# A perceiver block on one core: narrower waits, two more banks, and a first stage that starts on part of its weights

## The chip, the cores and the metric

The kernel runs on one core of one Trainium2 chip. The metric is the device time in microseconds of one execution. A profiled execution has besides a span, from the first to the last instruction recorded by the profiler. TensorE (PE) multiplies into eight PSUM banks of 128 x 512 fp32; VectorE (DVE), ScalarE (ACT) and GpSimd (POOL) work on vectors; SyncE (SP) issues almost all DMA.

## The reference

The input `x` is 256 x 256, the context 4096 x 192. Three sublayers are each added to `x` after a normalisation without weights:

```python
# 1: cross attention, 8 heads of 64
ctx = concatenate([context, prompt @ w_prompt, x @ w_img])   # 4096 + 64 + 256 = 4416 keys
q, k, v = x @ w_q, ctx @ w_k, ctx @ w_v
out = softmax(q k^T / 8) v @ w_out + b_out
# 2: causal self attention, 16 heads, low-rank projections folded into one matrix each, rotary
# 3: base SwiGLU MLP plus the best 2 of 8 expert SwiGLU MLPs, weighted by the router
```

All arrays are fp32. The results have to be near the fp32 reference.

## The kernel before

**Precision.** A product whose operands must be exact is split: each operand is a high part (`...h`, a ScalarE copy to the fp32r type) and a low part (`...l`, the difference, by VectorE or GpSimd), and three or so products of parts are summed in PSUM. The context (192 rows) is kept as `c1h`, `c1l` (its first 128 rows, high and low) and `cr` (the other 64 rows: high parts on one half of the partitions, low parts on the other). The weights of keys and values are loaded raw into `wraw` and split into `wk1h, wk1l, wkrh, wkrl` and `wv1h, wv1l, wvrh, wvrl`.

**First stage.** The 4416 keys are nine chunks of 512 (the last, chunk 8, has 320 and consists of prompt and image context). After the query products (L1215, into banks 7 and 6, `PV` and `DEN`) TensorE goes over the chunks c = 0 to 8, and in each makes

- `keys(0, c)` (L1271): five products into one bank, the keys of head pair 0. ScalarE copies them to the high part `ks` (`keys_hi`, L668, semaphore khi), VectorE makes the low part (`keys_lo`, L907, klo)
- `values(0, c)` (L1251, L1258): sixteen plus four products into two banks, the values of heads 0 to 3; ScalarE copies each bank out to `v` (`values_out`, L662, semaphore vp_out)
- `looks(0, c, ...)` (L1281): four products of the queries with the keys' high part, into four banks. VectorE takes each row's maximum (`look_max`, L913, pr_max)

ScalarE's `context_hi` (L639, L643) and GpSimd (L550 for `c1l`, L556 for `cr`) prepare the context one chunk ahead; for chunk 0 VectorE does GpSimd's part (L888, L893). Before chunk 7's keys `last_context` (L1227) makes chunk 8's context in banks 7 and 6.

**Banks.** A list `ring` holds bank numbers. `takes(what, release, count)` takes its first bank, appends it again, and notes which semaphore and count sets it free; `bank_free` makes TensorE wait for that of the bank's previous use. In the first stage the ring is banks 0 to 5, and a chunk takes seven.

**Folds.** TensorE then folds the second sublayer's low-rank matrices: `fold(0)` to `fold(4)` (L1304, L1308), `spread_max(0)` (L1290, the maxima of pair 0 on all partitions, copied by ScalarE to `mb`), and transposes in `fold(5)` to `fold(9)` (L1315). ScalarE copies each out (L693 to `wdt_s`, L699 to `weff_q`, `weff_k`, `weff_v`; semaphore fold_out). `wdt_s` lay over the bytes of `mb`.

**Attention.** Four pairs of heads p = 0 to 3, nine steps g each. A step makes the keys of pair p + 1 for one chunk, in pairs 1 and 2 also values of heads 4 to 7, `scores` for two units of two key tiles (L1361), looks for p + 1, and `attend` (L1376), products of exponentials with `v` that add up in bank 7 over the whole pair. VectorE subtracts the maximum (L957, into the ring buffers `ering`), ScalarE takes exponentials (L715, or L711 from the bank), GpSimd sums them (L572, L576). At a pair's end `sums_out(p)` (L729) copies bank 7 to `pvs` (semaphore pv_out), and the first `attend` of the next pair waits for it. On each engine the order is that of the code; no scheduler changes it.

Of the kernel before, what the change touches and what calls it, by code (L numbers as in the profile page):

```python
# [21 lines left out]
P = 128  # L22
# [109 lines left out]
def perceiver(nc, x, ctxT, promptT, w_prompt, w_img, w_q, w_k, w_v, w_out, b_out, wdT, ups, w_c,  # L132
              gate_w, base_wgu, base_wd, exp_wgu, exp_wd, rope, out):
    with ExitStack() as stack:
# [49 lines left out]
        ering = [at(f"ering{i}", [P, 2, 2, T], F32) for i in range(RING - 1)] + [ering_last]  # L184
        mb_at = base + top[0]
# [3 lines left out]
        den = at("den", [P, 512], F32)  # L189
        pvs = at("pvs", [P, T], F32)  # L190
        rden = at("rden", [P, T], F32)
        diag_at = base + top[0]
        esum = [at("esum", [P, 2, 2, T], F32), esum_odd]
# [22 lines left out]
        assert ering_at + 3 * 8 * C * 4 <= diag_at  # L216
# [9 lines left out]
        wraw = staged("wraw", [P, 4, 512])  # L226
# [90 lines left out]
        whi, wlo = sem("whi"), sem("wlo")  # L317
        chi, c1lo, c1lo8, crlo = sem("chi"), sem("c1lo"), sem("c1lo8"), sem("crlo")
# [87 lines left out]
        def hi_lo(p, lo, hi):  # L406

            if lo >= N_CTX:
                return ks8[:, p % 2, 0, lo - N_CTX:hi - N_CTX], ks8[:, p % 2, 1, lo - N_CTX:hi - N_CTX]
            return ks[:, 0, lo:hi], ks[:, 1, lo:hi]  # L410

# [57 lines left out]
        def _(sp):  # L469
# [129 lines left out]
        def _(act):  # L599
# [19 lines left out]
            def weights_hi(i):  # L619

                act.wait_ge((kw_in, vw_in)[i], 16)
                for k, w in enumerate(((wk1h, wkrh), (wv1h, wvrh))[i]):
                    act.activation(w[:, :], wraw[:, 2 * i + k, :], ACT.Copy).then_inc(whi, 1)
# [22 lines left out]
            weights_hi(0)  # L646
            context_hi(0)
            weights_hi(1)
# [41 lines left out]
            for i in range(5):  # L690
# [4 lines left out]

            for i, dst in enumerate((weff["q"][:, 0, :], weff["q"][:, 1, :], weff["k"][:, 0, :], weff["k"][:, 1, :],
# [3 lines left out]
            mb_copy(0)  # L700
# [30 lines left out]
            for p in range(PAIRS):  # L731
                for g in range(NCH):
                    u = p * NU + 2 * g
                    if p + 1 < PAIRS:
                        keys_hi(p + 1, next_chunk(g))
# [4 lines left out]
                    if g == 1 and p:  # L740
                        sums_out(p - 1)
# [95 lines left out]
        def _(dve):  # L837
# [34 lines left out]
            def weights_lo(i):  # L872
                for k, (w, h) in enumerate((((wk1l, wk1h), (wkrl, wkrh)), ((wv1l, wv1h), (wvrl, wvrh)))[i]):
                    dve.wait_ge(whi, 2 * i + k + 1)
                    dve.tensor_tensor(w[:, :], wraw[:, 2 * i + k, :], h[:, :].bitcast(F32), ALU.subtract).then_inc(wlo, 1)
# [22 lines left out]
            weights_lo(0)  # L898
            context_lo(0)
            weights_lo(1)  # L900
# [285 lines left out]
        def _(pe):  # L1186
# [33 lines left out]
            def last_context():  # L1220

                pe.wait_ge(ql_ready, 2)
# [14 lines left out]
            def values(half, c):  # L1237
# [4 lines left out]
                for g in pair:  # L1242
                    a, b = VG[g]
                    ps = bank_free("values", half, g)
                    terms = ((c1h, wv1h), (c1h, wv1l), (c1l, wv1h), (cr, wvrh), (cr, wvrl))[:5 if whole else 4]
                    for jt in range(a, b):
                        r = rows_of(jt)
                        keys = slice(jt * P, jt * P + r)
                        o = ps[0:r, (jt - a) * 256:(jt - a) * 256 + 256]
                        for t, (s, w) in enumerate(terms):  # L1250
                            ins = mm(o, s[:, keys], w[:, cols], start=(t == 0 and (whole or jt == a)), stop=(t == 4))  # L1251
                    if whole:
                        ins.then_inc(vp_done, 1)
# [9 lines left out]
            def keys(p, c):  # L1263
# [54 lines left out]
            pe.wait_ge(wlo, 2)  # L1318
            for c in range(NCH):
                if c == NCH - 2:  # L1320
                    last_context()
                pe.wait_ge(*((crlo_v, 1 + c // (NCH - 1)) if c in (0, NCH - 1) else (crlo, c)))
                if c < NCH - 1:
                    pe.wait_ge(c1lo, c + 1)
                else:
                    pe.wait_ge(c1lo8, 1)
                keys(0, c)
                if c == 0:
                    pe.wait_ge(wlo, 4)
# [12 lines left out]
            pe.wait_ge(fold_out, 10)  # L1342
# [337 lines left out]
```

## Time and profile before

| | us |
|---|---|
| median of 3 runs (lowest, highest) | 428.28 (428.02, 428.38) |
| profiled execution | 428.54 |
| its span | 426.5 |
| TensorE busy | 411.5 (96%) |
| VectorE busy | 323.1 (76%) |
| ScalarE busy | 240.2 (56%) |
| GpSimd busy | 177.1 (42%) |

The busy shares are averages over the first stage (to about 54 us), folds (to 62), attention (to 274), self attention, and the MLPs. The time of the profiled execution contains about 2 us outside the span. Idle time matters only on the engine that the others wait for at that place.

### The profile page before, as it was taken

The page shows a single profiled execution, that of the slowest core. Times are in us where ns is not written, and L with a number is a line of the kernel's source. Part 1 is how long each engine was busy: PE and PEld are TensorE (multiplying, and loading weights), DVE is VectorE, ACT ScalarE, POOL GpSimd, SP SyncE. Part 2 cuts the span into 40 slices and gives each one's busy share as a digit, 9 for nine tenths or more (in the row PEclk, how much of TensorE's full clock was granted, in tenths as well). Part 3 has the DMA queues.
Part 4 walks back from the last instruction along what each step waited for, and adds up shares of the span by engine and source line. Part 5 has one row for each costly group of instructions (what it writes and reads, how often), then busy time and mean ns, then how long its engine had stood idle before and what let it go on. Part 6 is the DMA issues. An engine that isn't in the chain of part 4 may idle for free.

```text
span 426.5 us, 9098 instructions
## 1 busy us (share of the span) xinstructions
PE 411.5 (96%) x3601; PEld 334.8 (78%) x3601; DVE 323.1 (76%) x599; ACT 240.2 (56%) x460; POOL 177.1 (42%) x110
## 2 busy tenths in 40 slices
PE   8899999999999999999999899999899999999997
PEld 7677766767677887877665666677789999999997
DVE  4687628888967869658999668548458899998883
ACT  4775465445555454454445656535557857777650
POOL 1556004888755665736888678804100000000000
PEclk9999999999999999999999999999999999999999
DMA  7964000000000000010000000399202636560000
GB/s 238 251 203 134 0 2 2 2 0 2 2 2 2 1 2 2 0 43 10 2 2 0 2 2 2 132 317 366 70 2 83 217 121 211 211 210 2 2 2 25
DMA packets 18938, 30.64 MB, mean 72 GB/s; under 512 B 2448, under 2 KB 14992, under 8 KB 18896
## 3 DMA queue, kind: packets, MB, share of 16 engines
q1 hardware_dynamic: 18768, 29.79, 21.5%
q8 instruction: 29, 0.48, 0.5%
q0 software_dynamic: 128, 0.26, 0.3%
q14 instruction: 13, 0.11, 0.1%
HBM read 29.79 MB, written 0.26 MB: 70 GB/s over the span
## 4 chain that ended last, share of the span: by engine, by line
PE 89%; DVE 4%; ACT 3%; DMA 2%; issue 1%; SPq 0%; DVEq 0%
PE bank L1376 14%; PE bank L1361 12%; PE bank L1271 11%; PE bank L1251 8%; PE bank L1604 6%; PE bank L1609 6%; PE bank L1605 6%; PE bank L1281 4%; PE bank L1627 3%; PE bank L1626 3%; PE bank L1629 3%; PE bank L1258 2%; PE bank L1468 2%; DMA wraw<-w_k 2%; ACT v L662 1%
## 5 line engine op out<-in xcount | busy, mean ns | idle before, releaser
L913 DVE TENSOR_REDUCE mx<-bank 128x1 f32<-128x512 f32 (+1 forms) x144 | 87.6, 659 | 21.9 <-PE bank L1281 21.7
L957 DVE TENSOR_TENSOR ering<-bank,mb 128x512 f32<-128x512 f32 (+1 forms) x128 | 79.4, 664 | 21.7 <-PE bank L1361 17.0
L715 ACT ACTIVATE ering<-ering 128x512 f32<-128x512 f32 (+1 forms) x128 | 74.1, 613 | 22.2 <-DVE ering L957 22.1
L576 POOL TENSOR_TENSOR esum<-esum,ering 128x1024 f32<-128x1024 f32 (+1 forms) x32 | 74.4, 2324 | 15.4 <-ACT ering L715 12.8
L576 POOL TENSOR_TENSOR esum_odd<-esum_odd,ering 128x1024 f32<-128x1024 f32 (+1 forms) x26 | 61.0, 2348 | 26.3 <-ACT ering L715 24.9
L1376 PE MATMUL bank<-ering,v 128*64 128x256 f32 (+1 forms) x560 | 69.1, 386 | 2.0 <-ACT pvs L729 2.0
L1361 PE MATMUL bank<-qh,ks 64*128 64x256 f32 (+1 forms) x560 | 63.4, 286 | 0.9 <-DVE ering L957 0.8
L668 ACT ACTIVATE ks<-bank 128x512 fp32r<-128x512 f32 (+1 forms) x36 | 20.7, 576 | 69.2 <-PE bank L1271 69.2
L1376 PEld LDWEIGHTS bank<-ering,v 128*64 128x64 f32 (+1 forms) x560 | 37.3, 136 | 25.1 <-issue 5.4
L1361 PEld LDWEIGHTS bank<-qh,ks 64*128 64x128 f32 (+1 forms) x560 | 48.0, 184 | 9.3 <-issue 7.9
L1604 PE MATMUL bank<-xh,gu_l 128*128 128x256 f32 x180 | 47.2, 284 | 0.0
L1605 PE MATMUL bank<-xh,gu_h 128*128 128x256 f32 x180 | 47.1, 283 | 0.0
L1361 PE MATMUL bank<-ql,ks 64*128 64x256 f32 x280 | 39.7, 278 | 0.0
L1609 PE MATMUL bank<-xl,gu_h 128*128 128x256 f32 x180 | 36.4, 284 | 0.0
L1604 PEld LDWEIGHTS bank<-xh,gu_l 128*128 128x128 f32 x180 | 34.5, 192 | 0.1
L1605 PEld LDWEIGHTS bank<-xh,gu_h 128*128 128x128 f32 x180 | 34.5, 192 | 0.0
L907 DVE TENSOR_TENSOR ks<-bank,ks 128x512 fp32r<-128x512 f32 (+1 forms) x36 | 24.0, 666 | 13.8 <-ACT ks L668 13.6
L810 ACT ACTIVATE hid_h<-hid 128x256 fp32r<-128x256 f32 (+1 forms) x54 | 22.3, 413 | 16.1 <-DVE hid L1126 11.1
L1626 PE MATMUL bank<-wd_h,hid_h 128*128 128x256 f32 x108 | 30.1, 283 | 0.0
L1627 PE MATMUL bank<-wd_l,hid_h 128*128 128x256 f32 x108 | 30.1, 283 | 0.0
L1281 PE MATMUL bank<-ks,qh 64*128 64x512 f32 (+1 forms) x144 | 29.4, 427 | 0.2 <-ACT v L662 0.2
L662 ACT ACTIVATE v<-bank 128x512 f32<-128x512 f32 (+1 forms) x36 | 19.1, 582 | 17.0 <-PE bank L1258 16.3
(218 smaller groups left out, 878.5 us busy)
## 6 DMA issues: line engine op xcount, KB each, us to landing
wgu<-exp_wgu SPq DMA_DIRECT2D x8, 1408.0 KB, 6.3
wd<-exp_wd SPq DMA_DIRECT2D x8, 640.0 KB, 7.3
wdt_s<-wdT SPq DMA_DIRECT2D x3, 1024.0 KB, 9.1
raw<-ctxT SPq DMA_DIRECT2D x3, 512.0 KB, 5.6
wgu<-base_wgu SPq DMA_DIRECT2D x1, 1408.0 KB, 6.5
wd<-exp_wd SPq DMA_DIRECT2D x16, 64.0 KB, 7.5
raw<-ctxT SPq DMA_DIRECT2D x6, 128.0 KB, 6.2
wd<-base_wd SPq DMA_DIRECT2D x1, 640.0 KB, 9.3
```

The source lines that it names most:

```text
L576: pool.tensor_tensor(acc_e, acc_e, ering[n % RING][0:r, :, part, :], ALU.add).then_inc(summed, 1)
L715: act.activation(e, e, ACT.Exp, scale=XD ** -0.5).then_inc(e_ready, 1)
L913: dve.tensor_reduce(mx[:, k, c:c + 1], bank_at["look", p, c, k][:, 0:keys_of(c)], AX_X, ALU.max).then_inc(pr_max, 1)
L957: dve.tensor_tensor(ering[u % RING][0:r, h, 0:n, :], bank_at["scores", u, h][0:r, 0:n * T].rearrange("p (n t) -> p n t", n=n), top_of, ALU ...
L1271: ins = mm(ps[:, 0:w], s[:, cols], m[:, chunk], start=(t == 0), stop=(t == len(terms) - 1))
L1281: mm(to[h][:, 0:w], qh[head(h), p, qt * P:(qt + 1) * P], high[head(h)], start=True, stop=True).then_inc(pr_done, 1)
L1361: ins = mm(to[h][0:r, t * T:(t + 1) * T], k[head(h)], q[head(h), p, :], start=(i == 0 and u not in DIRECT), stop=(i == 2))
L1376: ins = mm(PV[64 * h:64 * h + 64, 0:T], v[0:r, jt, d0:d0 + XD], ering[u % RING][0:r, h, t, :], start=(jt == 0), stop=(jt == JT - 1))
L1604: mm(o, parts[ct][1], xh[:, ct, :], start=(ct == 0), stop=False)
L1605: mm(o, parts[ct][0], xh[:, ct, :], start=False, stop=False)
L1609: ins = mm(o, parts[ct][0], xl[:, ct, :], start=False, stop=(ct == CC - 1))
L1626: mm(o, hh, wh, start=(i == 0), stop=False)
```

## The change

It has five parts, all in the first stage, the folds and the copies of a pair's sums.

1. The key weights are loaded in two pieces (128 columns, those of pair 0, then 384), and so are the value weights (256 and 256). ScalarE and VectorE split the first pieces before, and the later ones in chunks 1 and 3, and 2 and 4. `wraw` moves to the bytes of the keys' low part of chunks 4 to 7.
2. In chunk 0 each product waits for its own operand and not for all. The order of terms changes, and `values` goes over the terms outside and the tiles inside.
3. The ring gets bank 7 from chunk 2 and bank 6 from chunk 4 until `last_context`, which then waits for their last uses.
4. The table of the exponential is loaded before the folds' copies, `mb` has bytes of its own and is copied before the `weff` copies, and TensorE no longer waits for all ten fold copies.
5. `sums_out` stands first in step 1 of a pair.

```diff
@@ memory @@
+        den = at("den", [P, 512], F32)
+        pvs = at("pvs", [P, T], F32)
+        rden = at("rden", [P, T], F32)
+        esum = [at("esum", [P, 2, 2, T], F32), esum_odd]
         mb_at = base + top[0]
         mb = at("mb", [P, 2, 512], F32R)
...
-        assert ering_at + 3 * 8 * C * 4 <= diag_at
+        assert ering_at + 3 * 8 * C * 4 <= mb_at
...
-        wraw = staged("wraw", [P, 4, 512])
+        wraw = at("wraw", [P, 4, 512], F32, ks_at + 2 * N_CTX * 4 - 4 * 512 * 4)
@@ banks @@
         for c in range(NCH):
+            if c in (2, 4):
+                b = 7 if c == 2 else 6
+                ring.append(b)
+                last_use[b] = (ql_ready, c // 2)
+            if c == NCH - 2:
+                ring.remove(6)
+                ring.remove(7)
+                queries_out = last_use[6], last_use[7]
@@ SyncE @@
-            sp.dma_start(wraw[:, 0:2, :], w_k).then_inc(kw_in, 16)
+            sp.dma_start(wraw[:, 0:2, 0:P], w_k[:, :, 0:P]).then_inc(kw_in, 16)
             context_in(0)
-            sp.dma_start(wraw[:, 2:4, :], w_v).then_inc(vw_in, 16)
+            sp.dma_start(wraw[:, 2:4, 0:256], w_v[:, :, 0:256]).then_inc(vw_in, 16)
             sp.wait_ge(kw_in, 16)
             context_in(1)
+            sp.dma_start(wraw[:, 0:2, P:512], w_k[:, :, P:512]).then_inc(kw_later, 16)
+            sp.dma_start(wraw[:, 2:4, 256:512], w_v[:, :, 256:512]).then_inc(vw_later, 16)
@@ ScalarE, chunks @@
                 if c:
                     keys_hi(0, c)
+                if c in (1, 3):
+                    weights_hi(c // 2, True)
                 values_out(0, 2 * c)
                 values_out(0, 2 * c + 1)
 
+            load_table(ACT.Exp)
...
+            mb_copy(0)
...
                 act.activation(dst, bank_at["fold", 5 + i][:, :], ACT.Copy).then_inc(fold_out, 1)
-            mb_copy(0)
@@ ScalarE, pairs @@
                     u = p * NU + 2 * g
+                    if g == 1 and p:
+                        sums_out(p - 1)
                     if p + 1 < PAIRS:
                         keys_hi(p + 1, next_chunk(g))
                     if u:
                         exp_unit(u - 1)
                     if g == 0 and p:
                         mb_copy(p)
-                    if g == 1 and p:
-                        sums_out(p - 1)
@@ VectorE @@
+                if c in (4, 6):
+                    dve.wait_ge(wlo, c + 2)
                 keys_lo(0, c)
...
+                if c in (2, 4):
+                    weights_lo(c // 2 - 1, True)
@@ TensorE @@
-                pe.wait_ge(ql_ready, 2)
+                for used in queries_out:
+                    pe.wait_ge(*used)
...
+                to = [bank_free("values", half, g) for g in pair]
+                terms = ((c1h, wv1h), (c1l, wv1h), (cr, wvrh), (c1h, wv1l), (cr, wvrl))
+                for t, (s, w) in enumerate(terms):
+                    if half == 0 and c == 0:
+                        pe.wait_ge(*((whi, 3), (whi, 3), (whi, 4), (wlo, 3), (wlo, 4))[t])
+                    if t == 4 and not whole:
+                        continue
+                    for g, ps in zip(pair, to):
...
-                terms = ((wk1h, c1h), (wk1h, c1l), (wk1l, c1h), (wkrh, cr), (wkrl, cr))
+                terms = ((wk1h, c1h), (wk1l, c1h), (wk1h, c1l), (wkrh, cr), (wkrl, cr))
                 for t, (s, m) in enumerate(terms):
+                    if p == 0 and c == 0:
+                        pe.wait_ge(*((chi, 1), (wlo, 1), (c1lo, 1), (crlo_v, 1), (wlo, 2))[t])
...
-            pe.wait_ge(wlo, 2)
...
-                if c == 0:
-                    pe.wait_ge(wlo, 4)
...
-            pe.wait_ge(fold_out, 10)
+            pe.wait_ge(wlo, 8)
```

Where the banks change the order of waits, TensorE's instructions show it. This is the place at the keys of chunk 3, in the program before: the last looks of chunk 2 (L1281, `pr_max` is a maximum taken, `klo` a key's low part made), then the keys (L1271) and the first value product.

```order
L1281 MATMUL bank5<-ks_49,qh_55 128x512 [waits pr_max,khi]
L1281 MATMUL bank0<-ks_49,qh_55 128x512
L1281 MATMUL bank1<-ks_49,qh_55 128x512 [waits klo,pr_max,khi]
L1281 MATMUL bank2<-ks_49,qh_55 128x512
L1271 MATMUL bank3<-c1h_51,wk1h_59 128x512 [waits vp_out,c1lo,crlo]
```

The same place in the changed program (looks L1315, keys L1305):

```order
L1315 MATMUL bank5<-ks_49,qh_55 128x512 [waits pr_max,khi]
L1315 MATMUL bank0<-ks_49,qh_55 128x512
L1315 MATMUL bank1<-ks_49,qh_55 128x512 [waits ql_ready,pr_max,khi]
L1315 MATMUL bank7<-ks_49,qh_55 128x512
L1305 MATMUL bank2<-c1h_51,wk1h_59 128x512 [waits klo,c1lo,crlo]
```

The fourth look goes to bank 7, and the keys take bank 2, whose last use is chunk 2's keys (klo), instead of bank 3 with chunk 2's values (vp_out).

ScalarE at the folds, before: the copies out of the fold banks, then `mb`, then the first key copy of pair 1 and the table load that its first exponential needs.

```order
L662 ACTIVATE v<-bank 64x256 [waits c1lo,crlo,vp_done]
L693 ACTIVATE wdt_s<-bank 128x512 [waits fold_done] x5
L699 ACTIVATE weff_q<-bank 128x512 [waits fold_done] x2
L699 ACTIVATE weff_k<-bank 128x512 [waits fold_done] x2
L699 ACTIVATE weff_v<-bank 128x512 [waits fold_done]
L676 ACTIVATE mb<-bank 128x512 [waits mb_done]
L668 ACTIVATE ks_54<-bank 128x320 [waits kp_done]
L715 ACT_TABLE_LOAD
```

And in the changed program:

```order
L680 ACTIVATE v<-bank 64x256 [waits c1lo,crlo,vp_done]
L624 ACT_TABLE_LOAD
L624 ACTIVATE spare<-epst 128x1
L714 ACTIVATE wdt_s<-bank 128x512 [waits fold_done] x5
L694 ACTIVATE mb<-bank 128x512 [waits mb_done]
L721 ACTIVATE weff_q<-bank 128x512 [waits fold_done] x2
L721 ACTIVATE weff_k<-bank 128x512 [waits fold_done] x2
L721 ACTIVATE weff_v<-bank 128x512 [waits fold_done]
L686 ACTIVATE ks_54<-bank 128x320 [waits kp_done]
```

The table load moved ahead of all copies, and `mb` ahead of the three `weff` rows.

ScalarE at the beginning of pair 1, before: `mb` of the pair, exponentials of its unit 0, then step 1 with keys, exponentials of unit 1, the sums `pvs` and exponentials of unit 2.

```order
L676 ACTIVATE mb<-bank 128x512 [waits mb_done]
L715 ACTIVATE ering_79<-ering_79 128x512 [waits mid_ready] x2
L668 ACTIVATE ks<-bank 128x512 [waits kp_done]
L715 ACTIVATE ering_58<-ering_58 128x512 [waits mid_ready] x2
L729 ACTIVATE pvs<-bank 128x256 [waits pv_done]
L715 ACTIVATE ering_76<-ering_76 128x512 [waits mid_ready] x2
```

And in the changed program:

```order
L694 ACTIVATE mb<-bank 128x512 [waits mb_done]
L736 ACTIVATE ering_79<-ering_79 128x512 [waits mid_ready] x2
L750 ACTIVATE pvs<-bank 128x256 [waits pv_done]
L686 ACTIVATE ks<-bank 128x512 [waits kp_done]
L736 ACTIVATE ering_58<-ering_58 128x512 [waits mid_ready] x2
L736 ACTIVATE ering_76<-ering_76 128x512 [waits mid_ready] x2
```

The copy `pvs` moved ahead of the keys' copy and of one unit's exponentials.

## Rows read from the trace of the kernel before

**Rows 1.** The page: the chain by engine, and GB/s in 40 slices.

```profile
PE 89%; DVE 4%; ACT 3%; DMA 2%; issue 1%; SPq 0%; DVEq 0%
...
GB/s 238 251 203 134 0 2 2 2 0 2 2 2 2 1 2 2 0 43 10 2 2 0 2 2 2 132 317 366 70 2 83 217 121 211 211 210 2 2 2 25
```

**Rows 2.** Who TensorE waited for, 0 to 62 us: total, times, longest.

```profile
PE bank L1271 <- ACT v L662: 2.2, 7, 0.3
PE bank L1271 <- DVE cr L893: 1.2, 1, 1.2
```

**Rows 3.** The same view, 62 to 275 us.

```profile
PE bank L1376 <- ACT pvs L729: 2.0, 2, 1.1
PE bank L1271 <- ACT weff_v L699: 1.0, 1, 1.0
```

**Rows 4.** The chain in order of time, at the start: start, length, what.

```profile
1.65 6.80 DMA wraw<-w_k
...
11.06 0.42 DVE cr L893
...
12.02 1.41 PE bank L1271 x5
```

**Rows 5.** Instructions in order of time, 0 to 36 us: start, length, instruction, idle before.

```profile
7.07 3.74 PE L1215 MATMUL bank<-xnT,wq 128*128 128x256 f32 x16
...
9.53 0.61 ACT L639 ACTIVATE c1h<-raw 128x512 fp32r<-128x512 f32 x1
...
10.17 0.84 ACT L643 ACTIVATE cr<-raw 64x256 fp32r<-64x256 f32 x2
...
16.91 0.63 ACT L639 ACTIVATE c1h<-raw 128x512 fp32r<-128x512 f32 x1
```

**Rows 6.** The last load of chunk 0's context: its issue and time to landing.

```profile
L478 SPq DMA_DIRECT2D raw<-ctxT x1: 586/586/586, 3.2 to 3.2; - x1
DMA to landing us min/median/max: 6.2/6.2/6.2
```

**Rows 7.** Instructions in order of time, chunks 5 and 6.

```profile
38.52 1.09 ACT L662 ACTIVATE v<-bank 128x512 f32<-128x512 f32 x2 [1.56 <-PE bank L1258]
38.75 2.48 DVE L913 TENSOR_REDUCE mx<-bank 128x1 f32<-128x512 f32 x4 [1.07 <-PE bank L1281]
39.26 0.47 PE L1271 MATMUL bank<-c1h,wk1h 128*128 128x512 f32 x1 [0.31 <-ACT v L662]
...
41.64 1.52 POOL L556 TENSOR_TENSOR cr<-raw,cr 64x256 fp32r<-64x256 f32 x2
```

**Rows 8.** The chain, from the keys of chunk 6 to the extra context product.

```profile
39.26 1.40 PE bank L1271 x5
...
43.47 2.75 PE bank L1227 x16
```

**Rows 9.** The chain, chunk 8's values and pair 1's first keys.

```profile
51.65 1.77 PE bank L1251 x15
...
62.31 0.98 PE bank L1271 x5
```

**Rows 10.** Instructions in order of time, folds and first exponentials.

```profile
58.95 2.37 PE L1315 MATMUL bank<-ident,wdt_s 128*128 128x128 f32 x20
...
62.01 0.65 ACT L676 ACTIVATE mb<-bank 128x512 fp32r<-128x512 f32 x1
...
63.77 1.28 ACT L715 ACT_TABLE_LOAD   x1
...
65.06 1.20 ACT L715 ACTIVATE ering<-ering 128x512 f32<-128x512 f32 x2
```

**Rows 11.** Instructions in order of time, the beginning of pair 1.

```profile
115.02 1.23 ACT L715 ACTIVATE ering<-ering 128x512 f32<-128x512 f32 x2 [0.76 <-DVE ering L957]
...
118.60 1.14 ACT L715 ACTIVATE ering<-ering 128x512 f32<-128x512 f32 x2
...
120.16 1.95 PE L1376 MATMUL bank<-ering,v 128*64 128x256 f32 x16 [0.90 <-ACT pvs L729]
```

**Rows 12.** The same view, the beginning of pair 3.

```profile
240.40 1.95 PE L1376 MATMUL bank<-ering,v 128*64 128x256 f32 x16 [1.07 <-ACT pvs L729]
```

More of the change, by code:

```diff
@@ L225, in perceiver @@
         xn0 = staged("xn0", [P, TT, C])
-        wraw = staged("wraw", [P, 4, 512])
+        wraw = at("wraw", [P, 4, 512], F32, ks_at + 2 * N_CTX * 4 - 4 * 512 * 4)
+        assert stage[0] <= ks_at + N_CTX * 4
         wimg = at("wimg", [P, CC, D_CTX], F32, v_at + 8 * 2 * CHUNK * 4)
@@ L410, in hi_lo, with weight_columns @@
             return ks[:, 0, lo:hi], ks[:, 1, lo:hi]
+        def weight_columns(i, later):
+            first = (P, 4 * XD)[i]
+            return slice(first, 512) if later else slice(0, first)
         def head(h):
@@ L617, in _, with weights_hi @@
             xt_copy(0, 1, xnT0)
-            def weights_hi(i):
-                act.wait_ge((kw_in, vw_in)[i], 16)
+            def weights_hi(i, later):
+                act.wait_ge(((kw_in, vw_in), (kw_later, vw_later))[later][i], 16)
+                cols = weight_columns(i, later)
                 for k, w in enumerate(((wk1h, wkrh), (wv1h, wvrh))[i]):
-                    act.activation(w[:, :], wraw[:, 2 * i + k, :], ACT.Copy).then_inc(whi, 1)
+                    act.activation(w[:, cols], wraw[:, 2 * i + k, cols], ACT.Copy).then_inc(whi, 1)
             def queries_hi(i):
@@ L644, in context_hi @@
                 ins.then_inc(chi, 1)
-            weights_hi(0)
+            weights_hi(0, False)
             context_hi(0)
-            weights_hi(1)
+            weights_hi(1, False)
             queries_hi(0)
@@ L871, in _, with weights_lo @@
             layernorm(0, xs, xn0)
-            def weights_lo(i):
+            def weights_lo(i, later):
+                cols = weight_columns(i, later)
                 for k, (w, h) in enumerate((((wk1l, wk1h), (wkrl, wkrh)), ((wv1l, wv1h), (wvrl, wvrh)))[i]):
-                    dve.wait_ge(whi, 2 * i + k + 1)
-                    dve.tensor_tensor(w[:, :], wraw[:, 2 * i + k, :], h[:, :].bitcast(F32), ALU.subtract).then_inc(wlo, 1)
+                    dve.wait_ge(whi, 4 * later + 2 * i + k + 1)
+                    dve.tensor_tensor(w[:, cols], wraw[:, 2 * i + k, cols], h[:, cols].bitcast(F32), ALU.subtract).then_inc(wlo, 1)
             def queries_lo(i):
@@ L896, in context_lo @@
                     dve.tensor_tensor(c1l[:, cols], PV[:, 0:w], c1h[:, cols].bitcast(F32), ALU.subtract).then_inc(c1lo8, 1)
[L898 removed]
+            weights_lo(0, False)
             context_lo(0)
[L900 removed]
+            weights_lo(1, False)
             def keys_lo(p, c):
@@ L1241, in values @@
                 whole = len(rest_parts(c)) == 1
[L1242 to L1253, printed above, removed]
+                to = [bank_free("values", half, g) for g in pair]
[6 more added lines that the diff above has]
+                    for g, ps in zip(pair, to):
+                        a, b = VG[g]
+                        for jt in range(a, b):
+                            r = rows_of(jt)
+                            keys = slice(jt * P, jt * P + r)
+                            ins = mm(ps[0:r, (jt - a) * 256:(jt - a) * 256 + 256], s[:, keys], w[:, cols],
+                                     start=(t == 0 and jt == a), stop=(t == 4 and jt == b - 1))
+                        if t == 4:
+                            ins.then_inc(vp_done, 1)
                 if not whole:
@@ L1321, in _ @@
                     last_context()
-                pe.wait_ge(*((crlo_v, 1 + c // (NCH - 1)) if c in (0, NCH - 1) else (crlo, c)))
-                if c < NCH - 1:
+                if c == NCH - 1:
+                    pe.wait_ge(crlo_v, 2)
+                    pe.wait_ge(c1lo8, 1)
+                elif c:
+                    pe.wait_ge(crlo, c)
                     pe.wait_ge(c1lo, c + 1)
-                else:
-                    pe.wait_ge(c1lo8, 1)
                 keys(0, c)
-                if c == 0:
-                    pe.wait_ge(wlo, 4)
                 values(0, c)
```

6 lines of the change are left out of this document (1 added, 5 removed).

## The prediction

> **What bounds the kernel now.** I read the page first, then who waited for whom on TensorE, then the chain of waits, and last the instructions in order of time at the four places where TensorE stands still. The page says that 89% of the chain that ended last is TensorE's own work [rows 1], so only its idle gaps, and the few steps of other engines in the chain, can be won. The waits show the gaps: 1.2 us once, behind VectorE's cr, and 2.2 us in seven pieces of 0.3, behind ScalarE's copy of the values, in the first stage [rows 2]; 2.0 us in two pieces behind the copy pvs and 1.0 us behind weff_v in the attention stage [rows 3]. The change touches each. The question at each is what is late next.
>
> **Start (chunk 0).** Before, the chain begins with the 512 KB load of the key weights, landing at 1.65 + 6.80 = 8.45, and leads over ScalarE and VectorE's wk1l, wkrl, c1l and cr to the first key product at 12.02 [rows 4]. The query products begin at 7.07 and last 3.74 us, to 10.81 [rows 5]; what releases them is untouched. TensorE stands for 1.21 us.
> After, only 128 of 512 columns of the key weights are loaded and split first, and each product waits for its own operand. Suppose first that no load lands earlier. The weights land at 8.45; two copies of a quarter of the columns take less than the 0.42 us each of the smaller cr copies [rows 5], so ScalarE is free by 9.3. Chunk 0's last piece lands at 3.2 + 6.2 = 9.4 [rows 6]. Then c1h to 10.0 and the cr pair to 10.9 (0.61 and 0.84 us, [rows 5]), VectorE's cr pair (0.42 each, [rows 4]) to 11.75. TensorE's first product starts at 10.81; the fourth, which needs cr, is due three products later, at 11.6 (1.41 us for five, [rows 4]). With the semaphore's way 0.3 us are lost: gain 0.9. If the 384 KB less ahead of chunk 0 make it land 0.3 us earlier or more, nothing is waited for: gain 1.2. I take **1.1**.
> Moved work: the late columns cost two more copies and two more subtractions in each of two later chunks, of 384 and then 256 columns; by the full width's 0.61 us [rows 5], some 1.0 and 0.7 us on ScalarE in chunks 1 and 3, and as much on VectorE in chunks 2 and 4. ScalarE idles 1.56 us ahead of each v copy, VectorE 1.07 us ahead of its maxima [rows 7], so they fit. Without this cover VectorE would hand back a key bank late, and a chunk would lose up to 1 us. SP issues two more loads ahead of chunk 2's context, but stops waiting for the key weights sooner.
>
> **Banks (chunks 3 to 7).** From keys to the next work on TensorE a chunk takes 43.47 - 39.26 = 4.21 us [rows 8]; with 0.31 idle behind the v copy, since the next keys take the bank of the values just written, the period is 4.52 [rows 7]. With bank 7 from chunk 2 and bank 6 from chunk 4, the keys of chunks 3 to 6 wait for an older klo, an older maximum or the queries, all long done. Keys 1 and 2 still wait for the copy.
> What is late next is GpSimd: after the values of a chunk end (ScalarE's v at 38.52) its cr pair ends at 41.64 + 1.52 = 43.16 [rows 7]. The keys two chunks on can start 0.1 us later, 4.74 after the v copy's start. TensorE alone has the next keys 39.26 - 0.31 - 38.52 = 0.43 after that start, and those after them at 0.43 + 4.21 = 4.64. The v copy starts 4.21 - 0.43 = 3.78 after its own chunk's keys, so two chunks take 8.5 us instead of 8.4, a period of 4.25.
> Then the extra context product, which writes banks 6 and 7. It started freely at 43.47 [rows 8]; now it waits for chunk 6's first v copy, since bank 6 holds those values, and 0.3 is given back. From the start of keys 2 to it: before 4 x 4.52 + 4.21 = 22.29, after 2 x 8.5 + 4.52 = 21.52. Gain **0.75**. With no GpSimd limit it is 1.0; with each chunk held by VectorE's late weights 0.3.
>
> **Folds.** The last fold transpose ends at 58.95 + 2.37 = 61.32 [rows 10], but the keys of pair 1 start at 62.31, after weff_v [rows 9]. The wait for all ten fold copies is gone; the one in its place, for the weights' low parts, is met long before. The mb copy (0.65) now stands ahead of the weff copies and not behind them, where it ran to 62.66 [rows 10]; the sum of the six is the same, so ScalarE is free when keys end at 62.3, and its copy of them, VectorE's split and subtraction follow 0.99 us earlier.
> The table load of 1.28 us moves behind the last v copy, ahead of the first fold copy. It delays that by less than its length, and the copies are needed only by the transposes that start at 58.95 [rows 10]. Chunk 8's values are now written term by term over both groups, so its first group is complete after 14 of its 15 products rather than 10: 4 x 0.12 later (1.77 for 15, [rows 9]), and fold 0 takes its bank. Part of it is hidden, I take 0.15 off, with 0 and 0.5 as its ends. Term **0.84**, ends 0.5 and 1.0.
> On the load the row shows 1.28 us, with the exponential at 65.06 right behind it [rows 10]. The Trainium skill (ScalarE: Activation LUTs, What ACT_TABLE_LOAD costs) counts a drain too, 2.66 us in all. By that figure, an estimate, the fold copies run late until mb, and this term would be near 0.4. The trace disagrees: no drain stands between the load and the exponential.
>
> **Sums of a pair (pairs 1 and 3).** TensorE's products with v in a new pair overwrite bank 7, so they wait for pvs. Before, ScalarE makes it behind the keys' copy and an exponential, and TensorE is idle for 0.90 us until 120.16 [rows 11] and 1.07 us until 240.40 [rows 12]. Now the copy comes first. Its source, the last product of the pair before, is complete by the time of the exponential at 115.02, which lasts 1.23 us, so it runs at 116.3 in ScalarE's idle time and delays neither keys nor exponential. TensorE starts at 119.26. Its products for the third tile need the exponential that ends at 118.60 + 1.14 = 119.74, and two tiles take 1.95 / 2 us [rows 11], so it meets no new wait; pair 3 has the same form. Gain 0.90 + 1.07 = **1.97**. GpSimd's sums of exponentials don't start earlier, so it could become the bound in pair 3: the low end is 1.0.
>
> **Sum.** 1.1 + 0.75 + 0.84 + 1.97 = 4.66 us. Behind each place everything is released relative to TensorE. The profiled execution took 428.54 (span 426.5): 428.54 - 4.66 = 423.88. The median of the runs lies 0.26 below that execution. Forecast **423.6 us**, 1.1% faster.
>
> **Rivals.**
> *Only part arrives (0.27).* All terms at their low ends, 0.9, 0.3, 0.5 and 1.0, are 2.7: 425.6. For it: in the first stage three engines have less than 1.6 us to spare in a chunk, and they all get more to do. Against: each gap has one named releaser, which is moved.
> *Chunk 2's context is late (0.06).* Its c1h ran at 16.91 with no idle time ahead [rows 5], and is wanted 1.1 us earlier. SP issues it earlier too, but if the weights' shorter rows hold the DMA engines, TensorE waits for it and the start's term is lost: 424.7. The Trainium skill (DMA: Bandwidth & Descriptors, Bandwidth) speaks for this, as it wants 1 MiB in a load.
> *Slower (0.03).* The same mechanism, severe. The first slice moves 238 GB/s [rows 1]; the 1 MB of weights takes 4.4 us of that. If chunk 2's context came 4.7 us too late the sum would be cancelled, from 5.5 us on it is slower; at 105 GB/s for the weights that is reached, and 6.5 us would give 430.1. No row of the first stage has so low a rate over so long.
> *The gaps come back elsewhere (0.04).* They turn into waits of the next stage, as at the extra context product: 428.3. Against: behind folds and pairs there is no engine that [rows 3] shows TensorE waiting for as long.
>
> **How the numbers follow.** The forecast has 0.60, and its own range is 423.0 (1.2, 1.0, 1.0 and 1.97 give 5.2) to 424.6. With the two next cases the range is **422.8 to 425.8**; it leaves out about 0.15. A measurement can tell 0.2%, 0.9 us, from no change. Faster 0.93, within 0.2% 0.04, slower 0.03.
>
> **What would show it.** First key product at about 10.8; keys of chunks 3 to 6 with no wait behind v, a period near 4.25; the extra context product behind v; pair 1's keys straight behind the last transposes; no wait behind pvs. A first product after 11.5, a wait for raw in chunk 2, or a new wait for GpSimd or an exponential after 120 and 240 would make it wrong.

## The result, and the profile after

The changed kernel takes **425.2 us** (median of 8 executions, 424.64 to 426.63), the kernel before 428.15 beside it; the ratio is 0.9936 [0.9919, 0.9954]. On another chip it came out at 0.9938 [0.9916, 0.9960]. That is 2.7 to 2.95 us faster, inside the range, but 1.7 us short of the forecast gain of 4.66. In three of the eight executions TensorE's granted clock averaged 0.995 to 0.996 of full speed, and they took 426.26 to 426.63; the other five, at 0.999 to 1.000 ("full clock" below), took 424.64 to 425.22. The profiled execution took 425.22, at full clock, with a span of 423.2 us against 426.5.

The page, where the lines that answer to [rows 1] are the last two:

```profile
span 423.2 us, 9127 instructions
...
PE 86%; DVE 5%; DMA 3%; ACT 2%; POOL 1%; SPq 1%; issue 1%; DVEq 0%; POOLq 0%
...
GB/s 224 248 245 115 0 2 2 2 2 0 2 2 1 2 2 2 2 51 1 2 2 0 3 0 2 170 319 370 35 0 119 209 97 213 213 212 1 2 2 25
```

TensorE's share of the chain fell from 89% to 86%, and VectorE's and DMA's rose: new waits have come into the path. Who TensorE waited for, 0 to 62 us (answers to [rows 2]; total, times, longest):

```profile
PE bank L1315 <- ACT ks L686: 0.7, 1, 0.7
PE bank L1305 <- ACT v L680: 0.6, 2, 0.3
PE bank L1305 <- DVE ks L929: 0.6, 1, 0.6
PE bank L1305 <- POOL cr L573: 0.5, 2, 0.3
PE bank L1315 <- DVE ks L929: 0.3, 1, 0.3
```

The two groups of before (3.4 us) are gone but for 0.6, and 2.1 us of waits for other producers stand in their place. From 62 to 275 us (answers to [rows 3]) pvs and weff_v are gone and nothing took their place; what is left stood there before too:

```profile
PE bank L1324 <- DVE m L939: 1.0, 1, 1.0
PE bank L1393 <- DVE ering L984: 0.8, 2, 0.7
PE bank L1315 <- ACT v L680: 0.2, 1, 0.2
```

So the attention stage gave what it promised, and the first stage is where the gain was lost. The keys of chunks 0, 1, 2, 4 and 6, and the extra context product (the last row answers to [rows 8], the one of chunk 6 to [rows 7]):

```profile
10.43 0.58 PE L1305 MATMUL bank<-c1h,wk1h 128*128 128x512 f32 x1
15.06 0.47 PE L1305 MATMUL bank<-c1h,wk1h 128*128 128x512 f32 x1 [0.31 <-ACT v L680]
21.20 0.50 PE L1305 MATMUL bank<-c1h,wk1h 128*128 128x512 f32 x1 [0.34 <-POOL cr L573]
...
30.16 0.47 PE L1305 MATMUL bank<-c1h,wk1h 128*128 128x512 f32 x1 [0.56 <-DVE ks L929]
...
38.73 0.51 PE L1305 MATMUL bank<-c1h,wk1h 128*128 128x512 f32 x1 [0.19 <-POOL cr L573]
43.18 0.66 PE L1255 MATMUL bank<-prm,wprm 128*128 128x64 f32 x4 [0.22 <-ACT v L680]
```

The first keys come 1.6 us sooner than the 12.02 of [rows 4], chunk 1's too (15.06 for 16.68). Chunk 2's come at 21.20, where the kernel before had 21.19: between these two executions all of it is lost within chunk 1. The chain in order of time says to whom:

```profile
10.03 7.46 DMA raw<-ctxT
...
17.51 0.64 ACT c1h L657
...
18.22 1.28 POOL c1l L567
...
20.42 0.73 POOL cr L573
...
21.20 1.45 PE bank L1305 x5
...
25.26 2.47 DVE mx L935 x4
27.73 0.68 DVE wk1l L897
28.41 1.01 DVE wkrl L897
29.41 0.61 DVE ks L929
```

Two new things are on the path: the last piece of chunk 2's context, issued at 10.03 behind the two later weight loads and landing at 17.49, and VectorE's late low parts wk1l and wkrl, which put off the low part of chunk 3's keys, whose bank chunk 4's keys want. Here chunk 2's c1h stood idle 2.11 us for its load; in [rows 5] it ran at 16.91 with no wait.

From the folds on, the instructions in order of time (answers to [rows 10]):

```profile
53.99 1.28 ACT L624 ACT_TABLE_LOAD   x1
...
59.17 0.60 ACT L694 ACTIVATE mb<-bank 128x512 fp32r<-128x512 f32 x1
...
61.09 0.39 PE L1305 MATMUL bank<-c1h,wk1h 128*128 128x320 f32 x1
...
61.57 0.64 ACT L721 ACTIVATE weff_v<-bank 128x512 f32<-128x512 f32 x1
```

and the beginning of pair 1 (answers to [rows 11]; pair 3 reads the same, with its first product at 237.10 instead of the 240.40 of [rows 12]):

```profile
113.81 1.23 ACT L736 ACTIVATE ering<-ering 128x512 f32<-128x512 f32 x2 [0.76 <-DVE ering L984]
114.94 0.37 ACT L750 ACTIVATE pvs<-bank 128x256 f32<-128x256 f32 x1
...
117.97 1.95 PE L1408 MATMUL bank<-ering,v 128*64 128x256 f32 x16
```

Keys of pair 1 start before weff_v is copied; pvs is made straight behind the exponential, and the products with v have no idle time.

Cut at four marks, the 3.3 us between the two spans are:

| stretch | before | after | difference |
|---|---|---|---|
| to the keys of chunk 2 | 21.19 | 21.20 | 0.0 |
| from there to the extra context product | 22.2 | 21.98 | -0.2 |
| from there to the keys of pair 1 (62.31, 61.09) | 18.9 | 17.9 | -1.0 |
| from there to the end | 364.2 | 362.1 | -2.1 |

(The extra product's first instruction starts at 43.40 before; the chain's 43.47 in [rows 8] is the same work.)

### The profile page after: what moved, and what is told of

Same layout as the page of the kernel before. It is cut to its first block, busy times and chain, and to the rows that moved or that the text cites. A ratio compares the mean times of both kernels' runs of the same rounds, so it can differ in the third digit from the quotient of the medians.

```text
span 423.2 us, 9127 instructions
## 1 busy us (share of the span) xinstructions
PE 411.2 (97%) x3601; PEld 334.7 (79%) x3601; DVE 324.3 (77%) x603; ACT 240.8 (57%) x465; POOL 177.6 (42%) x110
## 4 chain that ended last, share of the span: by engine, by line
PE 86%; DVE 5%; DMA 3%; ACT 2%; POOL 1%; SPq 1%; issue 1%; DVEq 0%; POOLq 0%
PE bank L1408 14%; PE bank L1393 12%; PE bank L1305 10%; PE bank L1282 6%; PE bank L1636 6%; PE bank L1641 6%; PE bank L1637 6%; PE bank L1315 4%; PE bank L1659 3%; PE bank L1658 3%; PE bank L1661 3%; DMA raw<-ctxT 2%; PE bank L1500 2%; PE bank L1290 1%; DVE mx L935 1%
## 5 line engine op out<-in xcount | busy, mean ns | idle before, releaser
L1315 PE MATMUL bank<-ks,qh 64*128 64x512 f32 (+1 forms) x144 | 29.8, 430 | 1.2 <-ACT ks L686 0.7
L1641 PEld LDWEIGHTS bank<-xl,gu_h 128*128 128x128 f32 x180 | 28.1, 192 | 0.1
```

Of the source, the lines that this page charges most:

```text
L1315: mm(to[h][:, 0:w], qh[head(h), p, qt * P:(qt + 1) * P], high[head(h)], start=True, stop=True).then_inc(pr_done, 1)
L1641: ins = mm(o, parts[ct][0], xl[:, ct, :], start=False, stop=(ct == CC - 1))
```

## The experiments

Each was timed beside the kernel before on the same chip; the ratios are to that kernel. Theory A: the first stage's gain is lost because chunk 2's context comes late behind the later weight loads. Theory B: it comes late because the weights' rows are short. Theory C: VectorE's late low parts hold the key banks. The first four runs also ask if the single terms are real.

**pvs_alone**: the kernel before with only the copy moved.

```diff
                     u = p * NU + 2 * g
+                    if g == 1 and p:
+                        sums_out(p - 1)
...
-                    if g == 1 and p:
-                        sums_out(p - 1)
```

> The kernel before with part 5 alone: the copy pvs first in step 1 of a pair. My theory (the gains of pairs and folds arrived whole, and what the first stage won was lost within it) expects the waits of 0.90 and 1.07 us to go and nothing to come in their place: 426.2 us, 1.97 less than before. The rival (part of it turns into new waits behind GpSimd or exponentials) expects 1.0 less or smaller, 427.2 or more, with a new wait in pair 1 or 3.

426.75 us, 0.9961 [0.9948, 0.9973]: 1.7 us, span 424.0, no wait for pvs left. As expected.

**folds_alone**: only the earlier table load, mb ahead of the weff copies, and no wait for the ten fold copies.

```diff
+            load_table(ACT.Exp)
...
+            mb_copy(0)
...
-            mb_copy(0)
...
-            pe.wait_ge(fold_out, 10)
```

> The kernel before with part 4 alone: the table of the exponential loaded ahead of the fold copies, mb with bytes of its own and copied before the weff copies, and no wait of TensorE for all ten copies. My theory expects the first unit's exponentials of pair 0 about 0.8 to 1.0 us earlier, 427.3 us. The rival (the chain there is ScalarE's copies and not TensorE's wait, so that it only moves from weff_v to the next key copy) expects 0.4 us or less, 427.8 or more.

427.18 us, 0.9975 [0.9961, 0.9989]: 1.1 us. As expected.

**banks_alone**: only the two banks.

```diff
+            if c in (2, 4):
+                b = 7 if c == 2 else 6
+                ring.append(b)
...
```

> The kernel before with part 3 alone: banks 7 and 6 in the ring from chunks 2 and 4. No weights are split late here. My theory (in the changed kernel VectorE's late splits of the weights held a key bank for 0.56 us and GpSimd slowed beside them) expects a period near 4.25 us in chunks 3 to 6, the extra context product 0.7 us earlier than before (42.7 instead of 43.4), 427.4 us. The rival (the two banks give little by themselves, since GpSimd or VectorE's maxima bind) expects the extra product 0.3 us earlier at most, 427.9 us.

427.37 us, 0.9969 [0.9957, 0.9981]: 1.3 us, with 0.8 as the interval's near end. Keys 2, 3, 4, 5 and 6 and the extra product:

```profile
22.18 0.47 PE L1281 MATMUL bank<-c1h,wk1h 128*128 128x512 f32 x1 [0.31 <-ACT v L671]
26.33 0.50 PE L1281 MATMUL bank<-c1h,wk1h 128*128 128x512 f32 x1
30.67 0.50 PE L1281 MATMUL bank<-c1h,wk1h 128*128 128x512 f32 x1
34.83 0.50 PE L1281 MATMUL bank<-c1h,wk1h 128*128 128x512 f32 x1
39.15 0.50 PE L1281 MATMUL bank<-c1h,wk1h 128*128 128x512 f32 x1
43.60 0.66 PE L1237 MATMUL bank<-prm,wprm 128*128 128x64 f32 x4 [0.22 <-ACT v L671]
```

and what the weight load of keys 4 waited for (PEld loads the operand that a product holds still):

```profile
30.66 0.19 PEld L1281 LDWEIGHTS bank<-c1h,wk1h 128*128 128x128 f32 x1 [0.54 <-POOL cr L565]
```

Two chunks take 8.49 us, and the stretch 21.42: the forecast had 8.5 and 21.52. GpSimd's cr is what is late next, as forecast. The term is right by itself. In the changed kernel the stretch took 21.98, and the 0.56 us more are as long as the wait of keys 4 for VectorE.

**whole_weights**: the changed kernel without the split loads and late parts.

```diff
-            sp.dma_start(wraw[:, 0:2, 0:P], w_k[:, :, 0:P]).then_inc(kw_in, 16)
+            sp.dma_start(wraw[:, 0:2, :], w_k).then_inc(kw_in, 16)
...
-                if c in (2, 4):
-                    weights_lo(c // 2 - 1, True)
```

> The changed kernel with its part 1 undone: the weights of keys and values are loaded whole and split whole, as before; the waits per operand, the banks, the folds and pvs stay. My theory expects the keys of chunk 0 later than in the changed kernel (11.0 to 11.4 instead of 10.4 us), but the keys of chunk 2 at the same 21.2 or up to 0.5 us earlier, since chunk 2's context lands at about 16.4 and not at 17.5, and from there on no late splits: extra context product near 42.5 us instead of 43.2, whole time 424.5 us, 0.7 faster than the changed kernel. The rival (splitting the weights pays, and something else eats the banks' gain) expects 425.2 us or more.

424.3 us (423.19 to 426.52), 0.9896 [0.9874, 0.9917]: faster than the changed kernel by 1.7 us by the two ratios (0.0040 x 428), but its interval ends at 0.9917, where the changed kernel's two begin at 0.9919 and 0.9916, and by the medians at full clock (424.12 beside 428.48, 424.87 beside 428.15) it is 1.1 us. So as they were placed the split weights probably cost more than they bring. The products' own waits are kept in this kernel, and in its profiled execution the first keys start at 10.21 and not at the expected 11.0 to 11.4: they can come that early without the split. That execution is the longest of the six and the only one with a mean granted clock under 0.999 (0.995). Its keys 2 come at 22.94 and its extra product at 44.36, not at the expected 42.5; some 1.5 us of that is the clock, which was halved in chunk 1 (shown in the last section).

**changed_again**: the changed kernel on the chip of the next three.

> The changed kernel once more, unaltered, so that the next kernels stand beside it on one chip. It stood at 0.9936 [0.9919, 0.9954] of the kernel before, some 2.8 us faster; the kernel with whole weight loads and all the other parts stood at 0.9896. If the difference between them is the cost of the split weights, this one comes out near 0.994 again (425.5 us beside 428.3). If it was the draw of when the first loads land, it can come out anywhere from 0.989 to 0.994, and its first key product anywhere from 10.2 to 12.0 us.

424.89 us, 0.9938 [0.9916, 0.9960], its first keys at 10.34 and chunk 2's at 21.39: the late chunk 2 was not a draw of that first execution. Its five executions at full clock have a median of 424.33, the other two took 426.69 and 426.80.

**context_first**: the later weight loads go behind chunk 2's context, the late parts one chunk later.

```diff
             context_in(1)
-            sp.dma_start(wraw[:, 0:2, P:512], w_k[:, :, P:512]).then_inc(kw_later, 16)
-            sp.dma_start(wraw[:, 2:4, 256:512], w_v[:, :, 256:512]).then_inc(vw_later, 16)
             sp.wait_ge(raw_in[0], 48)
             context_in(2)
+            sp.dma_start(wraw[:, 0:2, P:512], w_k[:, :, P:512]).then_inc(kw_later, 16)
+            sp.dma_start(wraw[:, 2:4, 256:512], w_v[:, :, 256:512]).then_inc(vw_later, 16)
...
-                if c in (1, 3):
-                    weights_hi(c // 2, True)
+                if c in (2, 3):
+                    weights_hi(c - 2, True)
...
-                if c in (2, 4):
-                    weights_lo(c // 2 - 1, True)
+                if c in (3, 4):
+                    weights_lo(c - 3, True)
```

> The changed kernel with the later weight loads issued behind chunk 2's context instead of ahead of it, ScalarE's late high parts in chunks 2 and 3 and VectorE's late low parts in chunks 3 and 4. Theory A (the order of the loads and the late splits cost what the start won): chunk 2's context lands by 16.5 instead of 17.5, keys 2 start at 20.2 instead of 21.2, and 0.3 to 1.0 us come off the changed kernel, so 424.5 to 425.2 us where it has 425.5. Theory B (the rows of the weight loads are short and hold the DMA engines in any order): chunk 2's context is as late as before, no gain, 425.5. Theory C (VectorE's late low parts set the pace): keys 2 start earlier, but the delay turns up at the chunks behind the low parts, now 3 and 4, and 0.3 us or less is left of the gain.

**423.01 us** (422.99 to 423.04), 0.9888 [0.9874, 0.9903]: 1.9 us under the changed kernel by the medians, 1.3 by those at full clock (424.33), more than theory A's 1.0 either way, and with context_first_spread the fastest of all. It does not stand clear of whole_weights (0.9896). c1h of chunk 2, keys 2, 3 and 4, and the extra product:

```profile
15.14 0.63 ACT L657 ACTIVATE c1h<-raw 128x512 fp32r<-128x512 f32 x1
...
19.43 0.47 PE L1305 MATMUL bank<-c1h,wk1h 128*128 128x512 f32 x1 [0.31 <-ACT v L680]
23.55 0.50 PE L1305 MATMUL bank<-c1h,wk1h 128*128 128x512 f32 x1
27.90 0.50 PE L1305 MATMUL bank<-c1h,wk1h 128*128 128x512 f32 x1
...
40.91 0.66 PE L1255 MATMUL bank<-prm,wprm 128*128 128x64 f32 x4 [0.22 <-ACT v L680]
```

The context is there when ScalarE wants it, keys 2 start 1.77 us sooner, and the stretch to the extra product is 21.48, the forecast's 21.52. Of the theories, A holds, and what C says cost the changed kernel its 0.56 us and is gone here too. That VectorE's pair now costs nothing has, by the code, a reason in the banks: in chunk 3 the ring has seven banks and a chunk takes seven, so keys 4 need the bank of keys 3; from chunk 4 it has eight, and one late low part holds no one.

**long_rows**: each weight piece contiguous for a partition.

```diff
-            sp.dma_start(wraw[:, 0:2, P:512], w_k[:, :, P:512]).then_inc(kw_later, 16)
+            sp.dma_start(wraw[:, 768:1536], w_k[:, 256:1024]).then_inc(kw_later, 16)
```

> The changed kernel with the same bytes, order and pieces, but each weight piece contiguous for a partition (rows of 1, 2, 3 and 2 KB in place of two of 512 bytes, 1, 1.5 and 1 KB). Theory B (short rows hold the DMA engines): chunk 2's context lands 0.5 to 1 us earlier, and the kernel comes 0.5 to 1 us under the changed one, 424.5 to 425.0. Theory A (the order and amount of the loads ahead of the context, and the late splits): no difference over 0.2 us, 425.5.

424.26 us, 0.9915 [0.9902, 0.9927]: 0.6 us under the changed kernel by the medians, with overlapping intervals. All five executions are at full clock, though, and the changed kernel's at full clock have a median of 424.33, so that 0.1 us is left. Chunk 2's c1h still waits 1.67 us for its load and starts at 16.80; with short rows and the same order of loads it starts at 17.51, 17.71, 16.68 (splits_later) and 16.29 (start_alone). No part of the row length is shown, and theory B fails.

**context_first_spread**: the same, with one late low part in each of chunks 2 to 5.

```diff
-                if c in (3, 4):
-                    weights_lo(c - 3, True)
+                for i, k in {2: ((0, 0),), 3: ((0, 1),), 4: ((1, 0),), 5: ((1, 1),)}.get(c, ()):
+                    weight_lo_piece(i, k)
```

> The context-first kernel, with VectorE's four late low parts one at a time in chunks 2, 3, 4 and 5 instead of two each in chunks 3 and 4. Theory A: both reasons for the delay are off, and 1.0 to 1.4 us come off the changed kernel: 424.1 to 424.5, as fast as the kernel with whole weight loads. Theory C: this kernel differs from the context-first one by the 0.5 to 0.8 us that the pairs of low parts hold up keys 4 and 5. Theory B: no gain from either, 425.5.

423.02 us, 0.9889 [0.9875, 0.9904]. No difference from context_first: with the context early and eight banks, theory C has nothing left to explain.

**splits_later**: the changed order of loads, the late parts as in context_first.

> The changed kernel with its order of loads, but ScalarE's late high parts in chunks 2 and 3 and VectorE's late low parts in chunks 3 and 4, as in the context-first kernel. It parts the two edits of that kernel, which stood at 0.9888 where the changed kernel stood at 0.9938. If the order of the loads is the cause: chunk 2's context lands at 17 to 17.5 us as in the changed kernel and keys 2 start at 20.7 to 21.2; only the wait of keys 4 behind VectorE's ks (0.56 us) goes, and the ratio comes out near 0.9925 (about 425.0 beside 428.2). If the place of the splits is the cause, it comes out near 0.989 (423.5).

423.99 us, 0.9910 [0.9893, 0.9927]. The wait of keys 4 is gone (keys 3 and 4 at 24.52 and 28.87). Keys 2 start at 20.38, sooner than the 20.7 to 21.2 expected for this order, with c1h still waiting 1.65 us for its load. By the ratios (0.9938, 0.9910, 0.9888) a good half of context_first's gain is the place of the late parts and the rest the order of the loads. The traces divide it otherwise. Context_first has the same late parts, and its span is 0.9 us shorter (421.1 for 422.0), all of it there by keys 2 (19.43 for 20.38): that is the order of the loads. The changed kernel's spans (423.2 and 423.5) are 1.2 and 1.5 us longer; 0.56 of it is the wait of keys 4, and the rest the load that landed sooner here (c1h at 16.68 instead of 17.51 and 17.71) with the same order, a draw. The intervals overlap, and the shares in the time stay open.

**start_alone**: the kernel before with the new beginning only.

> The kernel before with the new beginning alone: the split loads, the late parts and the products term by term; the banks, the folds and pvs as before. The forecast had it 1.1 us faster than before, 427.2 beside 428.3. By the theory of the late context it loses what it gains and more: with chunk 2's keys 0.4 us later than the 20.7 to 21.2 that the kernel before has, and a period of 4.5 us behind it, 0 to 0.9 us slower than before, 428.3 to 429.2. By the sum of the single parts (1.7, 1.1 and 1.3 us against 2.7 to 2.9 of the whole) it would be 1.2 us slower, 429.5.

428.09 us, 1.0007 [0.9995, 1.0020]: no change where the forecast had 1.1 us of gain. In its profiled execution keys 2 come at 20.00 and not late, as was expected, but TensorE waits for VectorE's ks 0.9 us in three pieces behind it, and chunk 2's c1h for its load 1.24 us.

**start_context_first**: the same with the loads and late parts of context_first.

> The kernel before with the new beginning alone, and in it the later weight loads issued behind chunk 2's context, the late high parts in chunks 2 and 3, the low parts in chunks 3 and 4. By the theory of the late context it brings what the forecast promised for the beginning: 0.8 to 1.5 us faster than before, 426.8 to 427.5 beside 428.3, with keys 2 starting at 19.4 and chunk 2's context with no wait. If the gain of the context-first kernel came from something else, such as the splits beside the new banks, it is no faster than the start-alone kernel.

428.18 us, 1.0008 [0.9999, 1.0017]: the expected gain of 0.8 to 1.5 us did not come. Keys 2 do start at 19.52, but with six banks VectorE's pair is no longer free. TensorE's waits from 24 to 40 us:

```profile
PE bank L1304 <- DVE ks L919: 1.4, 1, 1.4
PE bank L1294 <- ACT v L671: 0.9, 3, 0.3
```

and VectorE's instructions behind the maxima of chunk 3:

```profile
30.45 0.68 DVE L892 TENSOR_TENSOR ql<-bank,qh 128x512 fp32r<-128x512 f32 x1
31.05 1.04 DVE L887 TENSOR_TENSOR wk1l<-wraw,wk1h 128x384 fp32r<-128x384 f32 x1
32.01 1.08 DVE L887 TENSOR_TENSOR wkrl<-wraw,wkrh 128x384 fp32r<-128x384 f32 x1
33.12 0.69 DVE L919 TENSOR_TENSOR ks<-bank,ks 128x512 fp32r<-128x512 f32 x1
```

VectorE has 1.34 us to spare in a chunk of 4.5 (its two gaps in the kernel before, 1.07 and 0.27); 0.68 + 1.04 + 1.08 = 2.8 leaves 1.46 over, and the wait is 1.4.

**start_spread**: the last kernel, with one late low part in each of chunks 2 to 5.

> The start-context-first kernel with VectorE's four late low parts in chunks 2, 3, 4 and 5, one in each, instead of a pair in chunk 3 and a pair in chunk 4. In that kernel TensorE's looks of chunk 4 waited 1.4 us for VectorE's ks, behind ql, wk1l and wkrl of 0.68, 1.04 and 1.08 us, where VectorE has 1.34 us to spare in a chunk of 4.52. If that is where the beginning's gain goes: one chunk now has 0.68 + 1.05 = 1.7 us to place and the others less than 1.1, so the wait is at most 0.4 us, and the kernel comes 1.0 us under the start-context-first one, 427.1 to 427.3 beside 428.2 and before's 428.1 (0.998). If the gain was never there (the first loads land when they land), it stands at 1.000 again.

TensorE's waits from 24 to 40 us:

```profile
PE bank L1300 <- ACT v L671: 0.9, 3, 0.3
PE bank L1310 <- DVE ks L925: 0.4, 1, 0.4
```

The wait fell from 1.4 to the forecast 0.4, so the cause of it is shown. The time did not follow as expected: 427.62 us beside a before of 427.55, 1.0002 [0.9993, 1.0011], not 0.998. The traces offer two reasons. From chunk 8's keys to pair 1's it takes 11.86 us (49.89 to 61.75) against 11.63 before (50.68 to 62.31), the price of writing the values term by term, 0.23. And the kernel before is not always as late at the start as in its profile: the first keys stood at 12.02 there, but at 10.86 in folds_alone, 11.00 in pvs_alone and 12.43 in banks_alone, all with its loads and its code up to there, and keys 2 at 21.19, 20.04, 20.79 and 22.18, where start_spread has 19.80. How often each happens was not measured, so it stays open whether the two make up the whole.

## Why the prediction was right and where it failed

**Pairs (1.97).** Right in mechanism and size: 1.7 us alone with 1.97 in its interval, and 2.1 in the span behind pair 1's keys. GpSimd did not become the bound.

**Folds (0.84).** Right: 1.1 us alone, 1.0 between the traces. The table load is 1.28 us in its new place too. ScalarE's first fold copy starts at 55.40 instead of 54.97 and the third is on time again; TensorE waits for none. The cost of the term order, taken as 0.15, measured 0.23.

**Banks (0.75).** Right alone in mechanism and in the trace (0.79, and 8.49 for two chunks against 8.5; the timed 1.3 has 0.8 as its interval's near end), and right in context_first. In the changed kernel only 0.2 of it arrived.

**Start (1.1).** Wrong. The first keys came at 10.43 rather than the forecast 10.8, but the whole term was lost by chunk 2, and alone it measured 0. Three steps failed:

- "SP issues two more loads ahead of chunk 2's context, but stops waiting for the key weights sooner". That was left without a price in the sum. The context's last piece was issued at 10.03, sooner than the 11.28 of before, and yet took 7.46 us to land, 1.1 later than before. The rival *chunk 2's context is late*, given 0.06, is what happened, and one of the prediction's own signs of being wrong, a wait for raw in chunk 2, came. But the rival named the wrong part. In the five traces with the later weights issued ahead of the context, chunk 2's c1h waits 1.24 to 2.40 us for its load, and long rows (1.67) are no exception; in the four with the context ahead it waits not at all and starts at 15.04 to 15.51. The cause is the loads' place in the queue. The rule of the Trainium skill that was cited for the rival (DMA: Bandwidth & Descriptors, Bandwidth), loads of 1 MiB or more, is about the size of a load and not its rows; no run here changes the sizes alone.
- "so they fit", of the late splits on VectorE. They were priced by the 0.61 us of a ScalarE copy, at 1.0 us; in the changed kernel they took 0.76 + 1.08, in a chunk with 1.34 to spare. The forecast even gave the price if the cover failed, up to 1 us; the wait was 0.56, near the 0.50 that 1.84 leaves over.
- The gap of 1.21 us in [rows 4] was taken as the kernel's, where it was that execution's. Other executions of the same beginning show 0.17, 0.25 and 1.79 (folds_alone, pvs_alone, banks_alone).

So the time is inside the whole range, but outside the likeliest case's own, 423.0 to 424.6, and nearest to *only part arrives* (425.6). It got there by another route than the low ends of all terms: pairs and folds came in full, the banks by a third, the start not at all. No case had both the start's term and most of the banks' gone; that the time still fell into the range is in part luck.

## What to carry to other kernels

A load that is issued ahead of another has its price at the other's landing: ask of each first-stage load when it is wanted, and put pieces that are wanted late behind those wanted next; between two traces here that order was worth 0.9 us. A narrow beginning is not a gain by itself: each product's own wait brought the first keys to 10.21 with whole weights too, and the split weights, well placed, do not stand clear of whole ones (0.9888 and 0.9896). Work moved into an engine's idle time must be priced with the engine's neighbours running, and put where a late result holds no bank. Read the first microseconds in several executions before taking a gap there for the kernel's.

## What the runs showed of the hardware

**VectorE and GpSimd slow one another.** In context_first, GpSimd's cr pair and VectorE's late value parts, in order of time:

```profile
34.83 1.53 POOL L573 TENSOR_TENSOR cr<-raw,cr 64x256 fp32r<-64x256 f32 x2
35.67 0.97 DVE L897 TENSOR_TENSOR wv1l<-wraw,wv1h 128x256 fp32r<-128x256 f32 x1
...
36.56 0.41 DVE L897 TENSOR_TENSOR wvrl<-wraw,wvrh 128x256 fp32r<-128x256 f32 x1
```

The same subtraction of 128 x 256 takes 0.97 us while GpSimd works and 0.41 when it has ended at 36.36. It goes the other way too: GpSimd's cr pair, 1.51 to 1.53 where VectorE has no such instruction, took 1.87 us beside wkrl in the changed kernel. VectorE's ks and ql, with one operand in a bank, kept 0.67 to 0.69 beside it. The Trainium skill (SBUF — State Buffer, Who interferes with whom) says that a VectorE instruction with two SBUF inputs contends with a GpSimd instruction that reads SBUF, and calls the contention an exclusive lock. The trace agrees that they contend. From 35.67 to the end of cr's second half at 36.36 is 0.69, and only 0.28 remain, less than the 0.41 of the other, so whether VectorE stood still all that time is not shown. The late parts were priced without it.

**First landings vary.** Loads of the same code land at different times: chunk 2's c1h, waiting for its load each time, starts at 17.51, 17.71, 16.68 and 16.29 in four traces with one order of loads and the same rows. At full clock the changed kernel's ten executions lie between 423.74 and 425.46 us; the four of context_first lie within 0.05, the four of context_first_spread within 0.25. That the landings make the difference fits, but four executions are few.

**The granted clock falls in some executions, and it costs some 1.5 us.** The page of whole_weights shows a slice below the others:

```profile
PEclk9899999999999999999999999999999999999999
```

The same four value products in chunk 0 and in chunk 1:

```profile
12.70 0.64 PE L1274 MATMUL bank<-wv1h,c1l 128*128 128x256 f32 x4
...
19.39 1.05 PE L1274 MATMUL bank<-wv1h,c1l 128*128 128x256 f32 x4
```

From 18.0 to 21.0 us of that trace the granted clock is 0.50, the level of 1.2 GHz, with full clock up to 17.5 and from 21.5 on. From 14.5 to 17.0 TensorE had been busy for 1.35 of 2.5 us, waiting for keys and context. Keys 1 to keys 2 take 6.06 us, where context_first takes 4.52: 1.54 us. The mean of such an execution is 0.995 or 0.996. It was found in 5 of the changed kernel's 15 executions, one of 6 each in whole_weights and splits_later, one of 11 each in start_alone and start_context_first, and in none of the 61 executions of the other experiments nor of the 81 of the kernel before whose clock is on record. All five kernels have the new beginning. But in the changed kernel's own trace TensorE had gaps at chunk 2 and kept its full clock, only one trace caught a fall, and what brings it is not shown.
